# Self-attention scores by row tiles, softmax subtractions on GpSimd, and a new order of the key and query work in a decoder layer

## What was changed

The block-diagonal copy of the keys goes. Keys are kept as `kT`, evacuated whole by ScalarE, and each head's scores are a product of 32 rows and 100 columns, four heads on different rows and in different banks. ScalarE splits the context's chunks between the evacuations of the keys. GpSimd subtracts the maxima, so that one exponential covers eight heads, and VectorE sums it. The decay bias is four operations instead of sixteen. Loads of the first weights are in halves, x in two parts, and the output bias loads later. The fills of keys go ahead of those of values, over 13 points, with K 4,0 among them. The stacking of queries is in two parts, that of keys by single units. Late splits, warming products and one transpose move. What is not shown are the waits, names and evacuations that follow from these, the split of the "qkv" rows' first products in halves on ScalarE's and VectorE's side, and `WARM_BETWEEN` (3) warming products after each transpose of the first normalisation.

```diff
-WARM_UP = 20
-IDLE_PRODUCTS = 5
+WARM_UP = 15
+WARM_BETWEEN = 3
...
-IDLE_AT = {(5, 1): ("T", 0), (5, 2): ("T", 0), (5, 3): ("T", 0), (5, 5): ("R", 0)}
+IDLE_AT = {(5, 1): (("T", 0), 5), (5, 2): (("T", 0), 5), (5, 3): (("T", 0), 5), (5, 5): (("R", 0), 9), (6, 0): (("E", 0), 3)}
...
-    ("M0", 2, [("K", 4, 0), ("K", 4, 1)]),
-    ("M4", 1, [("K", 5, 0)]),
-    ((0, 0), 2, [("K", 5, 1), ("V", 1, 0), ("K", 6, 0), ("K", 6, 1), ("K", 7, 0), ("K", 7, 1)]),
+    ("M0", 2, [("K", 4, 1), ("K", 5, 0)]),
+    ("M4", 1, [("K", 5, 1)]),
+    ((0, 0), 2, [("V", 1, 0), ("K", 6, 0), ("K", 6, 1)]),
+    ((1, 0), 3, [("K", 7, 0), ("K", 7, 1)]),
...
-        ("F1", [("K", 0, 0), ("K", 0, 1)]), ("F2", [("K", 1, 0)]), ("F3", [("K", 1, 1)]), ("F4", [("V", 0, 0)]),
-        ("F5", [("V", 0, 1)]), ("F6", [("V", 0, 2)]), ("F7", [("V", 0, 3)]), ("F8", [("V", 0, 4), ("K", 2, 0)]),
-        ("F9", [("K", 2, 1)]), ("F10", [("K", 3, 0), ("K", 3, 1), ("V", 0, 5)])):
+        ("F1", [("K", 0, 0)]), ("F2", [("K", 0, 1)]), ("F3", [("K", 1, 0)]), ("F4", [("K", 1, 1)]), ("F5", [("K", 2, 0)]),
+        ("F6", [("K", 2, 1)]), ("F7", [("V", 0, 0)]), ("F8", [("V", 0, 1)]), ("F9", [("V", 0, 2)]), ("F10", [("V", 0, 3)]),
+        ("F11", [("V", 0, 4), ("K", 3, 0)]), ("F12", [("K", 3, 1)]),
+        ("F13", [("V", 0, 5), ("K", 4, 0)])):
...
-    _lo = {4: ((4, 4), (4, 4), (4, 5), (5, 2)), 5: ((5, 4), (5, 5), (6, 1), (6, 2)), 6: ((6, 4), (6, 5), (6, 5), (7, 1)),
-           7: ((7, 2), (7, 4), (7, 4), (7, 5))}.get(_unit, ((_unit, 2), (_unit, 4), (_unit, 4), (_unit + 1, 1)))
+    _lo = {4: ((4, 4), (4, 4), (4, 5), (5, 2)), 5: ((5, 4), (6, 1), (6, 2), (6, 5)), 6: ((6, 5), (7, 1), (7, 1), (7, 2)),
+           7: ((7, 2), (7, 3), (7, 4), (7, 5))}.get(_unit, ((_unit, 2), (_unit, 4), (_unit, 4), (_unit + 1, 1)))
...
-        kbd = at("kbd", [P, KD, LB, HB, T], F32)
-        qT = at("qT", [P, KD, NTK], F32)
-        probs = ring("probs", LB, [T, KD, HB * T], F32)
-        pT = ring("pT", LB, [T, KD, HB * T], F32)
-        decay_bias = at("decay_bias", [T, KD, HB * T], F32)
...
+            for b in range(LB):
+                sp.dma_start(X[:, b, :], x_in[:, b, :]).then_inc(x_ld[b], 16)
             sp.dma_start(ident[:], ident_in).then_inc(ident_ld, 16)
...
+            sp.dma_start(vb_row, row_bias[:, 0:D]).then_inc(vb_ld, 16)
+            for piece in range(3, PIECE["xqkv", 2] + 1):
+                load(piece)
+            sp.dma_start(rows[:, D:], row_bias[:, D:]).then_inc(rows_ld, 16)
...
-            def stack_queries():
-
+            def stack_queries(i):
+
+                f = (slice(0, 1), slice(1, KD))[i]
+                sp.wait_ge(q_lo, f.stop)
                 for r, part in enumerate((qx_hi, qx_lo, qx_hi)):
-                    sp.dma_start(QS[HD * r:HD * r + HD, :, :, :], part[:]).then_inc(qs_ld, 16)
-
-            def stack_keys(p):
-
-                filled(sp, ("K", 2 * p + 1, 1))
-                if p >= 2:
-                    sp.wait_ge(st_mm, (2 * p - 2) * NC)
-                two = slice(2 * p % 4, 2 * p % 4 + 2)
+                    sp.dma_start(QS[HD * r:HD * r + HD, :, f, :], part[:, f, :]).then_inc(qs_ld[i], 16)
+
+            def stack_keys(u):
+
+                filled(sp, ("K", u, 1))
+                if u >= 4:
+                    sp.wait_ge(st_mm, (u - 3) * NC)
...
-            sp.wait_ge(q_lo, KD)
-            stack_queries()
-            stack_keys(1)
+            stack_queries(0)
+            stack_queries(1)
+            stack_keys(2)
+            stack_keys(3)
...
-                if u % 2 == 1 and u // 2 + 2 < NU // 2:
-                    stack_keys(u // 2 + 2)
+                if u + 4 < NU:
+                    stack_keys(u + 4)
...
-            for h in range(H):
-                pool.tensor_scalar(decay_bias[:, h // HB, (h % HB) * T:(h % HB + 1) * T], neg_dist[:],
-                                   softplus[:, 0, h:h + 1], None, ALU.mult).then_inc(decay_set, 1)
+            rates = softplus[:, 0, :].rearrange("q (f j) -> q j f", j=HB)
+            for j in range(HB):
+                pool.tensor_tensor(decay_bias[:, j, :].rearrange("q (f k) -> q f k", f=KD),
+                                   neg_dist[:].unsqueeze(1).to_broadcast([T, KD, T]),
+                                   rates[:, j, :].unsqueeze(2).to_broadcast([T, KD, T]), ALU.mult).then_inc(decay_set, 1)
...
+            def with_heads(m, column, op):
+                b, heads = m // 2, slice(m % 2 * H // 2, (m % 2 + 1) * H // 2)
+                pr = probs[b][:].rearrange("q j (f k) -> q (j f) k", f=KD)[:, heads, :]
+                return pool.tensor_tensor(pr, pr, column[b][:, heads].unsqueeze(2).to_broadcast([T, H // 2, T]), op)
+
+            def subtract_max(m):
+                pool.wait_ge(s1_max, m + 1)
+                with_heads(m, sm_max, ALU.add).then_inc(s1_sub, 1)
...
+            subtract_max(0)
+            subtract_max(1)
             scale_probs(0)
             scale_probs(1)
+            subtract_max(2)
+            subtract_max(3)
+            scale_probs(2)
             pool.wait_ge(rows_ld, 16)
             add_bias(ln1, 0, ob_row)
-            scale_probs(2)
             add_bias(ln1, 1, ob_row)
             scale_probs(3)
+            pool.wait_ge(o1_lo, LB)
             for k in range(2):
...
-                if i < KD:
-                    act.activation(qT[:, i, :], src, ACT.Identity, bias=qkb_col[:, i:i + 1],
-                                   scale=1.0 / WS).then_inc(qk_ev, 1)
-                    return
-                for j in range(HB // 2):
-                    r = slice(HD * j, HD * j + HD)
-                    last = act.activation(kbd[r, i - KD, :, j, :], src[r, :].rearrange("p (b t) -> p b t", b=LB),
-                                          ACT.Identity, bias=qkb_col[r, i:i + 1], scale=1.0 / WS)
-                last.then_inc(k_ev, 1)
+                turned, done = (qT, qk_ev) if i < KD else (kT, k_ev)
+                act.activation(turned[:, i % KD, :], src, ACT.Identity, bias=qkb_col[:, i:i + 1],
+                               scale=1.0 / WS).then_inc(done, 1)
...
-            act.wait_ge(kbd_set, 1)
-            qk_out(4)
-            qk_out(5)
-            split_piece("ctx0", 0)
-            qk_out(6)
-            qk_out(7)
-            split_piece("ctx0", 1)
+            split_half("qkv", 2, 1)
+            for i in range(KD, 2 * KD):
+                qk_out(i)
+                split(chunks_of(PIECE["ctx0", 0])[i - KD] if i < KD + KD // 2 else
+                      chunks_of(PIECE["ctx0", 1])[i - KD - KD // 2])
...
-                act.wait_ge(s1_max, m + 1)
-                for h in range(hf * H // 2, (hf + 1) * H // 2):
-                    pr = probs[b][:, h // HB, (h % HB) * T:(h % HB + 1) * T]
-                    last = act.activation(pr, pr, ACT.Exp, bias=sm_max[b][:, h:h + 1], accum_out=sm_sum[b][:, h:h + 1])
-                last.then_inc(s1_exp, 1)
+                pr = probs[m // 2][:, m % 2 * HB // 2:(m % 2 + 1) * HB // 2, :]
+                act.wait_ge(s1_sub, m + 1)
+                act.activation(pr, pr, ACT.Exp).then_inc(s1_exp, 1)
...
+                dve.tensor_reduce(sm_sum[b][:, half(hf)], by_head(b)[:, half(hf), :], AX.X, ALU.add).then_inc(s1_sum, 1)
...
-            keys_out(4)
-            keys_out(5)
-            keys_out(6)
-            keys_out(7)
-            v_out(0)
-            dve.wait_ge(decay_set, H)
+            dve.wait_ge(decay_set, HB)
             logits(0)
             logits(1)
-            v_out(1)
+            largest(0)
+            largest(1)
             split_piece("xqkv", 1)
             invert_sums(0)
             logits(2)
             logits(3)
+            dve.wait_ge(vb_ld, 16)
+            evacuate("F1")
+            v_out(0)
             invert_sums(1)
-            evacuate("F1")
+            evacuate("F2")
+            v_out(1)
+            evacuate("F3")
+            largest(2)
+            evacuate("F4")
+            largest(3)
             split_piece("xqkv", 2)
+            evacuate("F5")
             invert_sums(2)
-            evacuate("F2")
...
+            for i in range(KD):
+                rows_of(i, 0, 2)
+            for i in range(KD):
+                rows_of(i, 1, 2).then_inc(qk_mm, 1)
+            for i in range(KD, 2 * KD):
+
+                pe.wait_ge(qk_ev, i - KD + 1)
+                rows_of(i).then_inc(qk_mm, 1)
...
-            def scores(m):
-                b, hf = m // 2, m % 2
-                for f2 in range(2):
-                    f = 2 * hf + f2
-                    mm = pe.matmul(bank(score_bank(m, f2), T, HB * T), qT[:, f, tokens(b)],
-                                   kbd[:, f, b, :, :].rearrange("p j t -> p (j t)"), start=True, stop=True)
+            def scores(b):
+
+                for f in range(KD):
+                    for j in range(HB):
+                        r = slice(HD * j, HD * j + HD)
+                        mm = pe.matmul(psum[0:T, SCORE_BANK + j, f * T:f * T + T], qT[r, f, tokens(b)],
```

(157 more changed lines are left out.)

141 lines of the change are left out of this document (57 added, 84 removed).

## The computation

```python
# B=16, T=100, D=512, 16 heads of 32; context (16, 722, 512)
def _L0_attn_ref(x, qkv_w, qkv_b, out_w, out_b, decay_alpha):
    q, k, v = ...                       # x @ qkv_w.T + qkv_b
    logits = jnp.einsum('bhqd,bhkd->bhqk', q, k) / SCALE
    logits = logits - softplus(decay_alpha)[:, None, None] * dist[None]
    out = jnp.einsum('bhqk,bhkd->bhqd', softmax(logits), v)
    return out @ out_w.T + out_b        # after heads are merged
x = x + _L0_attn_ref(_layernorm(x), ...)
x = x + _L0_xattn_ref(_layernorm(x), ctx_1024, W_qkv, W_proj, b_proj)
                                        # softmax(q k^T * scale) v over 722 context rows
x = x + _L0_ffn_ref(_layernorm(x), router_w, router_b, expert_w)
                                        # top 6 of 16 experts, each 512 x 512
```

## The kernel as it stood

| | before |
|---|---|
| time of the profiled execution | 252.25 us |
| its span on the slowest core | 250.4 us (cores 243.8 to 250.4) |
| busy: TensorE, VectorE, ScalarE, GpSimd | 224.9, 172.3, 151.6, 137.0 us |
| chain that ended last: PE, DVE, DMA, POOL, ACT, issue | 41, 19, 11, 9, 8, 6% |
| 0 to 50 us: PE busy; granted clock by tens | 39.50 us; 1.00, 0.83, 0.90, 0.93, 1.00 |
| 50 to 80 us: PE busy; granted clock | 30.00 us; 1.00 |
| 80 to 100 us: PE busy; granted clock | 18.38 of 20 us; 1.00 |
| 140 to 160 us: PE busy; granted clock | 16.56 of 20 us; 0.94 |
| 160 to 180 us: PE busy; granted clock | 16.50 of 20 us; 0.93 |

### Its profile

The page is one execution under the profiler, slowest core; times in us unless marked ns, Lnnn a source line. Parts: engine busy times, 40 slices in busy tenths (PEclk is TensorE's granted clock), DMA queues, the critical chain, the costliest instruction groups (busy, mean ns, idle before and its releaser), DMA issues.

```text
span 250.4 us, 6386 instructions; the slowest of 8 cores (243.8 to 250.4 us)
## 1 busy us (share of the span) xinstructions
PE 224.9 (90%) x2564; PEld 171.6 (69%) x2564; DVE 172.3 (69%) x314; ACT 151.6 (61%) x370; POOL 137.0 (55%) x133
## 2 busy tenths in 40 slices
PE   7397599999999799898999888988799999999994
PEld 3295256565577465665666556887679899999893
DVE  1758299688342457679897686799434894999743
ACT  2766978995382138877998979589313660953000
POOL 5089804620436006746786955569799108309593
PEclk9889799999999999999999999799799999999999
DMA  7999583200996997008946964001592069470001
GB/s 137 325 282 336 206 317 118 86 35 4 132 235 208 128 131 297 0 3 117 207 194 98 143 276 170 3 3 7 135 388 113 1 123 371 170 317 0 3 0 65
DMA packets 11752, 36.83 MB, mean 147 GB/s; under 512 B 5506, under 2 KB 6274, under 8 KB 8778
## 3 DMA queue, kind: packets, MB, share of 16 engines
q1 hardware_dynamic: 11724, 36.44, 53.0%
HBM read 30.96 MB, written 0.42 MB: 125 GB/s over the span
## 4 chain that ended last, share of the span: by engine, by line
PE 41%; DVE 19%; DMA 11%; POOL 9%; ACT 8%; issue 6%; SPq 3%; POOLq 1%; DVEq 0%; ACTq 0%
PE psum L1225 27%; DVE ew_lo L866 9%; DMA raw<-ctx 7%; POOL acc L616 6%; PE psum L1424 4%; DVE negm L1082 3%; POOL P_lo L602 3%; DMA QS<-qx_hi 2%; PE psum L1481 2%; PE psum L1271 2%; DMA gateB<-gate_scratch 2%; ACT P_hi L832 2%; PE psum L1450 2%; ACT P L833 2%; ACT probs L725 1%
## 5 line engine op out<-in xcount | busy, mean ns | idle before, releaser
L602 POOL TENSOR_TENSOR P_lo<-P,P_hi 128x400 f16<-128x400 f32 (+1 forms) x48 | 52.6, 1106 | 38.8 <-ACT P L833 38.7
L1225 PE MATMUL psum<-nT_hi,ew_hi 128*128 128x100 f16 (+1 forms) x368 | 68.7, 228 | 0.6 <-DVE tmp L979 0.6
L1225 PE MATMUL psum<-nT_lo,ew_hi 128*128 128x100 f16 (+1 forms) x368 | 68.8, 228 | 0.0
L1225 PE MATMUL psum<-nT_hi,ew_lo 128*128 128x100 f16 (+1 forms) x368 | 68.8, 228 | 0.0
L866 DVE SCALAR_TENSOR_TENSOR ew_lo<-raw,ew_hi 128x512 f16<-128x512 f32 x64 | 48.3, 802 | 0.7 <-ACT ew_hi L649 0.7
L649 ACT ACTIVATE ew_hi<-raw 128x512 f16<-128x512 f32 x64 | 37.4, 629 | 14.6 <-DMA raw<-expert_w 11.6
L616 POOL TENSOR_TENSOR acc<-acc,tmp 128x800 f32<-128x800 f32 (+1 forms) x15 | 25.0, 1664 | 26.2 <-DVE tmp L979 24.4
L1225 PEld LDWEIGHTS psum<-nT_hi,ew_hi 128*128 128x128 f16 x368 | 37.0, 101 | 0.9 <-DVE tmp L979 0.8
L1225 PEld LDWEIGHTS psum<-nT_hi,ew_lo 128*128 128x128 f16 x368 | 37.0, 100 | 0.0
L1225 PEld LDWEIGHTS psum<-nT_lo,ew_hi 128*128 128x128 f16 x368 | 36.9, 100 | 0.1
L1082 DVE TENSOR_REDUCE negm<-psum 100x1 f16<-100x722 f32 x32 | 29.0, 908 | 7.9 <-PE psum L1424 7.5
(11 more groups left out here) (158 smaller groups left out, 503.7 us busy)
## 6 DMA issues: line engine op xcount, KB each, us to landing
raw<-expert_w SPq DMA_DIRECT2D x16, 1024.0 KB, 11.9
raw<-xqkv_w SPq DMA_DIRECT2D x3, 1024.0 KB, 10.0
raw<-ctx SPq DMA_DIRECT2D x4, 722.0 KB, 9.0
KS<-k_hi SPq DMA_DIRECT2D x8, 361.0 KB, 6.9
raw<-qkv_w SPq DMA_DIRECT2D x2, 1024.0 KB, 11.7
KS<-k_lo SPq DMA_DIRECT2D x4, 361.0 KB, 10.1
raw<-qkv_w SPq DMA_DIRECT2D x2, 512.0 KB, 7.6
raw<-out_w SPq DMA_DIRECT2D x1, 1024.0 KB, 5.9
```

The costliest lines, as they stand in the source:

```text
L602: pool.tensor_tensor(P_lo[r][0:m, 0:HB * T], P32[r][0:m, :], P_hi[r][0:m, 0:HB * T], ALU.subtract).then_inc(p_los, 1)
L1225: mm = pe.matmul(dst, a, b, start=(n == 0), stop=(n == 3 * KD - 1), skip_group_check=parts > 1)
```

## Forecast, written ahead of the run

TensorE was taken to bound the kernel up to about 80 us, then TensorE, VectorE and GpSimd in turn. Gains of 2.3 + 1.4 + 0.5 = 4.2 us took 253.0 to 248.8 us, range 244.5 to 252.8 us.

## Timing with the edit

New time over old: 1.0122, so slower.

The changed kernel takes 254.91 us (median of 20 runs) against 252.97 us (median of 20) for the kernel before. The ratio is 1.0122, with a 95% interval from 1.0098 to 1.0147: it is slower by 1.2%, where 248.8 us had been forecast.

A forecast was written before the change was run, and what follows sets the result against it.

The forecast's parts named there:

- late moves: Fill waits in late stretches where the clock was 0.93 and 0.94; 0.5 us net gain, since warming products take time.
- Scores and load: Before the first key fill: scores save 4.9 us, context's load an estimated 1.4; fill starts about 2.3 us earlier.
- the 3 us set aside for the two value products and a lower clock: Given back before the scores: both value products stand behind the keys, so TensorE idles longer and loses clock.
- The softmax chain: GpSimd's four passes of 1.52 us stay covered by fills; VectorE's order may hold the first transpose for 1 us.
- The idle 1.4 us ahead of the stacked products: TensorE's idle time at the end of query stacking goes, as one key half stands ahead; 1.4 us for it all.
- the moved key half: One of two key halves (3.86 us together), now ahead of query stacking; saves work later only where TensorE limits.
- The way to the other side: Serial softmax and fuller VectorE queue stall TensorE 3 us before the transposes, late order gives back 3 us: 255 us.

## Review

### Why the prediction was wrong

The forecast was 248.8 us by a sum of gains: an earlier first key fill, no idle time ahead of the stacked queries, and a little from the late moves. The measured time is 254.91 us, ratio 1.0122 (1.0098 to 1.0147).

The main cause of the outcome is one that the sum did not have. The second sequence's gates make a round trip through memory, and in the changed kernel one core of each neighbouring pair waits for them. From the gates to the first product with them it takes 10.6 to 11.9 us on that core and 8.1 to 8.5 on its neighbour, where the kernel before took 8.3 to 9.1 on all eight. In both profiles the end follows 42.0 to 42.8 us behind that product on every core, and the time is that of the slowest core. With that broadcast sent some 26 us earlier, with the first sequence's gates in it, nobody waits for it: the changed kernel then took 0.9973 of the kernel before (0.9942 to 1.0004), and the kernel before with the same edit on the same chip 0.9969 (0.9923 to 1.0016). The loss is not there. (The changed kernel itself was timed on two other chips, at 1.0122 and 1.0136, and not on this one.) The mean gap between the two cores of a pair was 5.3 us in the changed kernel and 2.7 us in the kernel before on one chip; on the chip of the early broadcast it was 1.6 us with it and 2.0 us in the kernel before. The late moves alone, put into the kernel before, did not bring the wait (8.1 to 9.1 us); the early stages alone did (up to 10.2 us). What in the early stages brings it is open. A guess is that neighbours now reach their second gates together: 0.1 to 2.4 us apart in their own times, and 1.5 to 5.4 us in the kernel before. But with the late moves alone they were 0.9 to 2.8 us apart and no core waited as long, so nearness in this sense does not explain it, and the profiles do not show when two cores started. Whether the neighbour's broadcast or its expert loads do the slowing is open too; holding the expert loads back until the broadcast had landed did not settle it. The Trainium skill (HBM Reference, Specifications (TRN2)) says that the two cores of a pair share the bandwidth of one memory stack. The trace agrees with a shared resource, 8.6 us for the broadcast's first part beside 4.3 on the neighbour, and does not show which one it is.

Point by point:

- Scores and load: an earlier first key fill by 2.3 us was forecast. It came 4.6 us earlier (36.1 to 31.5 us). The two score groups took 0.96 us each, 1.9 us in all, where 2.5 was estimated, and the 3 us set aside for the two value products and a lower clock was mostly not needed. The mechanism was right and the size too small.
- The softmax chain: it was forecast that the fills cover the new passes on GpSimd and VectorE but for 1 us. They did not. TensorE waited 4.2 us among the fills, where it had waited 0.3. With the two key halves that moved there, 3.9 us, this is 7.8 of the 8.3 us by which the stretch from first fill to the end of the query product grew (39.1 to 47.4 us), and the whole 4.6 us were given back before the stacked products began (82.9 us before, 83.1 after). This step failed first. One part is shown: a subtraction on GpSimd took 4.60 us and not the 1.52 that had been read for its shape, since VectorE was splitting weights at the same time. With the splits held back until it was done it took 1.5 us and TensorE's longest wait fell from 2.0 to 0.8 us. But the start of the stacked products, counted from the first score, moved only from 59.0 to 58.7 us. That the rest is VectorE's own queue, which had gained four sums and kept its splits and evacuations, is argued from the releasers of TensorE's waits and not shown by a run.
- The idle 1.4 us ahead of the stacked products went, as forecast, and the moved key half saved about 1.9 us by the first router's logits (156.1 to 154.2 us).
- The late moves: 0.5 us of gain was forecast. They cost. Alone in the kernel before they took 1.0067 (1.0017 to 1.0116). They put four of VectorE's splits, 4.13 us, ahead of the copy of the first gates, where three, 1.88 us, had stood, and the 1.9 us of lead ended there. This step had the wrong sign. With the late moves taken out of the changed kernel the copy of the first gates came 83.6 us behind the first stacked product, not 85.3 as with them, so this lead then lives.
- The way to the other side was named as a slow softmax chain and a late order that gives back, 255 us. The chain and the late order are both there, but by the medians over cores nothing was lost up to the second gates (194.2 us in both), and the slower core of each pair even had them earlier (194.0 to 195.3 us, where it was 195.0 to 197.6 before). The loss came from the wait of the pair's slower core, which no term had; that 255 us is close to what was measured is luck.

The table of the profile before showed spans of 243.8 to 250.4 us. The forecast read one core, and took for granted that what it gains the slowest core gains.

### What to carry to other kernels

Where all cores run one program and the metric is the slowest core, look at both cores of a pair before summing: a small round trip through memory that is just covered on both today (1.8 us of store and wait and 6.4 us of landing, behind 8.5 us to the first use) has no slack left for a store of 2.9 us and a landing of 8.6. Send such data early, or put more work behind it. A GpSimd pass priced from a row where VectorE was idle is priced too low if VectorE splits weights beside it, and a row of splits should not be packed ahead of a short copy that the next stage waits for.

### What the runs showed of the hardware

- GpSimd's operation on 100x800 fp32 took 1.52 us alone, 4.60 us when VectorE ran four splits of 0.62 us with two operands beside it, and 3.71 us beside four more; with the splits held back, two such operations took 3.00 us. The excess of 3.1 us is the splits' 2.49 us and a little more. The Trainium skill (SBUF — State Buffer, Who interferes with whom) says that an operation of VectorE with two inputs in SBUF contends with one of GpSimd that reads SBUF, by a lock which the one that issues first holds for its whole instruction. The trace agrees that they keep each other out, but not on who holds the lock: the subtraction is recorded as starting at 28.11 us, 0.73 us ahead of the first split, and all four splits still ran through at 2.49 us together.
- The other side stands still too. Ahead of the first gates' copy, the kernel before had three splits in 1.88 us, and GpSimd's operation on 128x400 beside them took 2.31 us (0.94 alone); in the changed kernel two of four splits took 1.43 and 1.44 us, and GpSimd's two operations beside them 1.07 and 1.22 us.
- A store of 6.2 KB and the wait for it took 1.34 to 1.39 us on most cores, 1.8 us on some, and 2.9 to 4.2 us on some cores whose neighbour sent its own gates within 3.1 us of the same point of its own time. The first part of the broadcast (350 KB) landed in 4.2 to 8.6 us. The order within a pair changed from run to run.
- Thirty-two fp32 products of 32 rows and 100 columns on separate rows and banks took 0.96 us, against 2.85 to 4.57 us for eight wide ones with a block-diagonal operand.
